# An image and expert block on one core: the first expert's rows awaited by whole pairs, and the last stretch's sums one image ahead

### What does this kernel compute?

```python
x = x + conv_ref(ln_c(x), ...)        # per image: 8 heads of attention over channels
t = to_tokens(x)                      # 16 x 1024 tokens of 128
xf = ln_t(t)
top_w, top_i = top_k(xf @ Wg + bg, 2) # two of E = 8 experts for each token
w = softmax(top_w)
for e in range(8):
    h = gelu(xf @ W1[e] + b1[e])      # 128 -> 512
    out += w_dense[:, e:e+1] * (h @ W2[e] + b2[e])
x = from_tokens(t + out)
```

### What was edited?

VectorE counts, before the last image's rows are placed, how many whole pairs expert 0 already has, and puts the count in a new column of the table. SyncE reads it; for a pair below the count it waits for images 0 to 14 alone, for any other for all 16, and so for the first pair of expert 1. In phase 3 VectorE sums the rows of image n + 1 before it adds the residual to image n.

```diff
--- before.py
+++ after.py
@@ -81,6 +81,8 @@
 BUFFERS = 8
 W_IMAGES = 4 * HID // TOKENS
 HALF_SENDS = SUBS // 2 * TOP
+LANDED = 16 * HALF_SENDS
+ALL_LANDED = LANDED * IMAGES // 2
 
 BACK = [(), (), (0, 1), (2, 3), (4, 5), (6, 7), (8, 9, 10, 11), (12, 13, 14, 15)]
 MASKED = -1e30
@@ -167,7 +169,9 @@
 
         counts, pairs = sb("counts", [P, E]), sb("pairs", [P, E])
         over = sb("over", [P, E, MOST])
-        table = sb("table", [P, 2 * E], I32)
+        table = sb("table", [P, 2 * E + 1], I32)
+        whole, whole_pairs = sb("whole", [P, 1]), sb("whole_pairs", [P, MOST])
+        whole_count = sb("whole_count", [P, 1])
 
         xg = sb2("xg", [P, SUBT, ROW])
         xh, xl = sb2("xh", [P, TILE], F32R), sb2("xl", [P, TILE], F32R)
@@ -210,7 +214,7 @@
             gram_done gram_ready gw_done gwk_ready wgw_ready scores_done ss_ready rlog_done rseed_ready rnewton qk_ready sct_ready scm_done
             smax_ready sbias_ready ex_ready srec_ready wouts_ready n_done n_ready m_done m_ready
             y_done x2_ready x2_turned stats2_done mom2_done var2_ready log2_done seed2_ready newton2 nb2_ready xf_ready
-            fold_steps lg_ready top_steps dtop_ready etop_ready ranks_done gate_steps rows_ready send_due
+            fold_steps whole_steps whole_ready lg_ready top_steps dtop_ready etop_ready ranks_done gate_steps rows_ready send_due
             ident_copied table_steps table_ready fill_ready
             xg_turned xh_ready xl_ready up_done gelu_done hi_by_act hi_by_vec lo_done down_done y_out y_turned
             marks_copied mark_steps y_scaled orow_ready copied masked z_added z_turned result_ready""".split()
@@ -348,6 +352,13 @@
                     return
                 pair = 0 if next_e > e else nc.s_assert_within(
                     g - next_g0 + 1, 1, MOST - 1, skip_runtime_bounds_check_because="an expert has MOST pairs at most")
+                if e == 0:
+                    if next_e == 0:
+                        rows_of_expert_0(pair)
+                    else:
+                        for par in range(2):
+                            for half in range(2):
+                                sp.wait_ge(rows_sent[par][half], ALL_LANDED)
                 for j in range(2):
                     if next_e > e and j == 0:
                         sp.wait_ge(filled[next_e], 16 * LEAST)
@@ -365,9 +376,16 @@
             lasts = last_turns(sp)
             for e in range(2):
                 fill_up(e)
-            for par in range(2):
+            sp.wait_ge(S["whole_ready"], 1)
+            whole_pairs_of_0 = sp.value_load(table[0:1, 2 * E:2 * E + 1], min_val=0, max_val=MOST)
+
+            def rows_of_expert_0(pair):
+
                 for half in range(2):
-                    sp.wait_ge(rows_sent[par][half], 16 * HALF_SENDS * IMAGES // 2)
+                    sp.wait_ge(rows_sent[0][half], ALL_LANDED)
+                    sp.wait_ge(rows_sent[1][half], (pair >= whole_pairs_of_0) * LANDED + (ALL_LANDED - LANDED))
+
+            rows_of_expert_0(0)
             sp.wait_ge(filled[0], 16 * LEAST)
             for j in range(2):
                 load_rows(0, 0, j)
@@ -1006,6 +1024,18 @@
                                      flat(w2h[:, e, :, :]).bitcast(F32), ALU.subtract).then_inc(S["w_lo"], 1)
                 return lo_step
 
+            def whole_pairs_before_last(n, par):
+
+                ve.wait_ge(S["gate_steps"], (IMAGES - 1) * GATE_STEPS)
+                ve.tensor_scalar(whole[:, :], free_row[:, 0:1], 1.0 - PAIR, None, ALU.add).then_inc(S["whole_steps"], 1)
+                ve.wait_ge(S["whole_steps"], 1)
+                ve.tensor_tensor(whole_pairs[:, :], whole[:, :].broadcast_to([P, MOST]), fulls[:, :], ALU.is_gt)\
+                  .then_inc(S["whole_steps"], 1)
+                ve.wait_ge(S["whole_steps"], 2)
+                ve.tensor_reduce(whole_count[:, :], whole_pairs[:, :], AX.X, ALU.add).then_inc(S["whole_steps"], 1)
+                ve.wait_ge(S["whole_steps"], 3)
+                ve.tensor_copy(table[:, 2 * E:2 * E + 1], whole_count[:, :]).then_inc(S["whole_ready"], 1)
+
             def expert_table():
 
                 now = lambda: ve.wait_ge(S["table_steps"], Step.at)
@@ -1103,7 +1133,8 @@
                 ve.memset(other_head[r, r], 0.0).then_inc(S["masked"], 1)
             ve.wait_ge(S["masked"], 1 + HG)
             ve.wait_ge(S["pool_consts"], POOL_CONSTS)
-            phase1(ve, chain, extra=[(place("nb1", 0) + 0.005, folded), (place("nb1", 0) + 0.01, constants), (place("ss", 0) - 0.01, softmax_constants)]
+            phase1(ve, chain, extra=[(place("nb1", 0) + 0.005, folded), (place("nb1", 0) + 0.01, constants), (place("ss", 0) - 0.01, softmax_constants),
+                                     (place("x2", IMAGES - 1) - 0.01, whole_pairs_before_last)]
                    + [(WEIGHTS_AT + e * HALF_PERIOD + WEIGHTS_LO, weight_lo(e)) for e in range(E)])
             expert_table()
             lasts = last_turns(ve)
@@ -1130,7 +1161,11 @@
             ve.sem_inc(S["z_added"], 2)
             ve.sem_inc(S["result_ready"], 2)
             ve.wait_ge(x2_back, 16 * IMAGES)
-            phase3(ve, z_add, result)
+            z_add(0, 0)
+            for n in range(IMAGES):
+                if n + 1 < IMAGES:
+                    z_add(n + 1, (n + 1) % 2)
+                result(n, n % 2)
 
 
         @block.gpsimd
```

### What did one profiled run look like?

The page is one execution under the profiler, slowest core; times in us unless marked ns, Lnnn a source line. Parts: engine busy times, 40 slices in busy tenths (PEclk is TensorE's granted clock), DMA queues, the critical chain, the costliest instruction groups (busy, mean ns, idle before and its releaser), DMA issues.

```text
span 938.0 us, 16820 instructions
## 1 busy us (share of the span) xinstructions
PE 720.5 (77%) x4193; PEld 661.2 (70%) x4193; DVE 658.4 (70%) x2132; ACT 534.7 (57%) x1195; POOL 557.4 (59%) x552
## 2 busy tenths in 40 slices
PE   5776757777677520299999999999999999993443
PEld 4665546555566410299999999999999999992332
DVE  3688888888878741177777787777777777772554
ACT  3556456565455410177777777777777777771000
POOL 1037777777777777356766666667666667674000
PEclk9889998999988765599999999999999999997555
DMA  5153635335333223222324252244325322524992
GB/s 193 39 179 101 210 120 167 120 123 183 105 120 119 95 75 124 64 65 80 121 84 160 76 162 85 84 153 123 129 80 198 86 80 77 172 66 172 416 401 113
DMA packets 53335, 124.78 MB, mean 133 GB/s; under 512 B 13081, under 2 KB 29250, under 8 KB 51234
## 3 DMA queue, kind: packets, MB, share of 16 engines
q1 hardware_dynamic: 29858, 77.09, 25.3%
q0 software_dynamic: 17088, 35.55, 11.0%
q10 hardware_dynamic: 6336, 11.54, 3.4%
HBM read 65.35 MB, written 58.79 MB: 132 GB/s over the span
## 4 chain that ended last, share of the span: by engine, by line
PE 56%; POOL 18%; DVE 10%; issue 10%; DMA 2%; ACT 2%; SPq 1%; POOLq 1%; DVEq 0%; ACTq 0%
POOL rows L1146 17%; PE pR L402 7%; PE pM L407 7%; PE pM L408 7%; PE pM L409 7%; PE pT L407 3%; PE pT L409 3%; PE pT L408 3%; PE pX L407 3%; PE pX L409 3%; PE pX L408 3%; PE pT L402 3%; DVE f_tm L1124 2%; PE pX L402 2%; DVE stats L781 2%
## 5 line engine op out<-in xcount | busy, mean ns | idle before, releaser
L1166 POOL DMA_INDIRECT outs<-y_tm,orow x276 | 305.8, 1108 | 164.2 <-DVE y_tm L1076 99.7
L1146 POOL DMA_INDIRECT rows<-f_tm,slot x256 | 247.7, 968 | 134.1 <-issue 78.7
L1048 DVE TENSOR_TENSOR hl<-t_cm,hh 128x768 fp32r<-128x768 f32 x184 | 176.8, 961 | 50.6 <-ACT hh L723 47.0
L407 PE MATMUL pM<-hh,weights 128*128 128x384 f32 x368 | 127.8, 347 | 0.0
L408 PE MATMUL pM<-hl,weights 128*128 128x384 f32 x368 | 123.9, 337 | 0.0
L409 PE MATMUL pM<-hh,weights 128*128 128x384 f32 x368 | 123.8, 336 | 0.0
L713 ACT ACTIVATE t_cm<-pT,cols 128x384 f32<-128x384 f32 x184 | 97.1, 579 | 38.3 <-PE pT L409 38.3
L713 ACT ACTIVATE t_cm<-pX,cols 128x384 f32<-128x384 f32 x184 | 97.1, 573 | 0.0
L723 ACT ACTIVATE hh<-t_cm 128x768 fp32r<-128x768 f32 x92 | 77.9, 847 | 30.2 <-PE pM L409 24.8
L1036 DVE TENSOR_TENSOR xl<-pR,xh 128x384 fp32r<-128x384 f32 x92 | 51.3, 557 | 50.6 <-ACT xh L704 49.6
L402 PE MATMUL pR<-ident,xg 128*128 128x128 f32 x276 | 47.0, 280 | 40.7 <-DMA xg<-rows 39.3
(11 more groups left out here) (186 smaller groups left out, 1637.2 us busy)
## 6 DMA issues: line engine op xcount, KB each, us to landing
xg<-rows SPq DMA_DIRECT2D x92, 198.0 KB
images<-in_x SPq DMA_DIRECT2D x32, 512.0 KB, 4.1
images<-outs SPq DMA_DIRECT2D x10, 1024.0 KB, 12.1
x2d<-images SPq DMA_DIRECT2D x16, 512.0 KB, 4.9
images<-x2d SPq DMA_DIRECT2D x16, 512.0 KB
out<-images ACTq DMA_DIRECT2D x16, 512.0 KB, 7.6
rows<-z SPq DMA_DIRECT2D x16, 396.0 KB, 3.4
z<-outs SPq DMA_DIRECT2D x6, 1024.0 KB, 10.1
```

The lines of the kernel that those rows point to most:

```text
L407: pe.matmul(dst, ah, bh, start=start, stop=False)
L1048: ve.tensor_tensor(hl[half][:, :], h[half][:, 0:HALF * TILE], hh[half][:, :].bitcast(F32), ALU.subtract)\
L1146: po.indirect_dma_start(rows[:, :], bass.IndirectOffsetOnAxis(ap=slot[par][:, k, s:s + 1], axis=0), f_tm[par][:, s, :], None).then_inc(row ...
L1166: po.indirect_dma_start(outs[:, :], bass.IndirectOffsetOnAxis(ap=orow[j][:, s:s + 1], axis=0), y_tm[j][:, s, :], None).then_inc(outs_sent[ ...
```

### How fast was the old version?

| what | value |
|---|---|
| time, median of 3 runs | 940.37 us (939.94 to 942.62) |
| the profiled execution's own time | 939.76 us |
| its span | 938.0 us |
| busy: PE, DVE, POOL, ACT | 77%, 70%, 59%, 57% |
| granted TensorE clock, mean | 0.883 of full speed |
| phase 2, first load's issue to the start of the last `outs` send | 388.28 to 855.81 us, 46 pairs |
| phase 3, first load's issue to the end | 858.11 to 938.0 us |

### Did it help?

Change in run time: -3.5%.

The changed kernel takes 907.42 us (median of 4 runs, 905.47 to 909.5) against 940.15 us of the kernel before in the same session: 0.9647 of it, with a 95% interval of 0.962 to 0.9674, so 32.7 us less. The forecast was 912 us, from 904 to 920.

A forecast was written before the change was run, and what follows sets the result against it. GpSimd's sends were taken to bound the stretch between images and expert pairs, DMA and then the VectorE-TensorE ring the last stretch. 940.4 - 14 - 14 = 912 us, range 904 to 920.

The forecast's parts named there:

- The first load's time: Between images and expert pairs: SyncE's first pair load needs image 14's sends alone and goes out at 368.7, 19.5 us earlier.
- let a send land 2.3 us after its start: Between the phases: a send lands about 2.3 us after its start, so image 14's last is there near 367.9.
- GpSimd still sends until 386.8, then reads eight table entries: Between the phases: GpSimd's reads follow its sends and take about 5.5 us, so its first output send starts near 392.5.
- a stall of 4 to 6 us: Early expert pairs: the second pair's scaling waits some 4 to 6 us for landed sends, and TensorE with it.
- 14 us net: Between images and expert pairs: gain left of the 19.5 us earlier first load after GpSimd's late reads and sends, about 14 us.
- strongest way to no gain: Expert pairs: GpSimd's late sends hold up many pairs and colliding loads and stores slow DMA, about 939 us; same time 0.02.
- the DMA would set the pace at 425 GB/s: Last stretch: with sums ahead, 25.2 MB at 425 GB/s take 59 us; the end comes near 924 instead of 938, 14 us.
- a ring of VectorE and TensorE: Last stretch before the change: after DMA, the ring VectorE, TensorE, VectorE sets the end; images take 4.5 us each.
- VectorE's own 2.4 us an image: Last stretch: summing an image ahead takes the ring down to VectorE's own two additions, about 2.4 us.

### Why was the prediction right in its direction and size, and where a step failed?

**The main cause: two waits went, and each is worth what its own stretch shows.** The first pair's load went out 12.83 us after the table of pairs was ready instead of 31.25, because it no longer waits for the last image's sixteen sends, which take GpSimd about 20 us. That is 18.4 us. Summing one image ahead cut the last stretch (phase 3, from its first load to the end) from 79.89 to 65.34 us, 14.55 us. With the earlier load alone the kernel took 923.51 us and kept a last stretch of 79.7 us. With the sums alone it took 924.80 us and had one of 65.1 us. The kernel before took 938.86 us beside both. So neither gain lives off the other.

**The first load's time was right, in part by luck.** It was forecast 19.5 us earlier, at 368.7, and came at 368.49, 19.8 us earlier. Only 18.4 us of that are the wait, since the table was also ready 1.37 us sooner. Relative to the table it came about 1 us later than forecast. The forecast let a send land 2.3 us after its start. Image 14's last send, begun at 364.27, landed at 368.43, 4.2 us after it, and SyncE's wait for that ended at 368.46. The list of SyncE's waits in the changed kernel (355 to 400 us: line, what ended the wait, us, times, longest) has it.

```profile
SPq L389 <- DMA rows<-f_tm,slot: 2.7, 1, 2.7
```

L389 is the line of the wait for expert 0's fill-up stores, but the same instruction waits for image 14's sends, and those two stores had landed by 365.78, before it began. So two errors nearly cancelled: the landing took 1.9 us more than was counted, and the send began 1.4 us sooner. The trace of the kernel before has the same slow landing: its image 14's last send began at 365.64 and landed at 369.76, 4.1 us after. In the changed kernel SyncE's four fill-up stores landed from 364.2 to 368.2; the sends begun at 361.75, 363.01 and 364.27 took 3.1 to 4.2 us to land, the one begun at 360.49 took 2.3. That the stores slowed the sends is likely from this, but no run shows it.

**The step that failed: "GpSimd still sends until 386.8, then reads eight table entries".** From it the prediction took 5.5 us of reads, a late first output send, a stall of 4 to 6 us, and so 14 us net. In the changed kernel the first output send comes 0.30 us after the last row send, and phase 2 ends 17.85 us earlier. The trace before had already shown why: the chain of waits between the phases (start us, us, what) has GpSimd's sequencer reading the table, "POOLq L254", in the middle of the sends.

```profile
371.65 0.02 issue
371.68 0.51 POOLq L254
...
376.40 0.02 POOLq L254
...
385.54 0.30 issue
385.84 2.28 DMA rows<-f_tm,slot
```

The reads ran from 371.68 to about 376.4 us, while sends were worked off until 386.8. At 371.68 twelve sends had yet to start: (385.84 - 371.95) / 1.26 + 1. The sequencer had put them all in the queue and gone on. The Trainium skill, page "Advanced Engine Details and Errata", section "Sequencer and Instruction Queues", says that engine instructions wait in a queue while the sequencer goes on to control instructions; the trace agrees. The same section gives GpSimd's queue a depth of 8; the twelve sends here are more than that, and the measurement decides.

**What hung on that step exists, but was sized too high.** When GpSimd was made to wait for its sends to land before it read, the first output send started 8.17 us after the last row send's end. VectorE waited 5.30 us for a buffer, and the span grew by 4.9 us, to 910.5. So the stall that the prediction feared exists, but only if the reads come late. Its size of 4 to 6 us is not confirmed: the 4.9 us belong to a first output send at 395.03, 2.5 us later than the 392.5 that the prediction reckoned with, because the landing was waited for as well. At 392.5 the same wait would have been about 2.8 us (estimate: 5.30 - 2.5). Its "strongest way to no gain", many pairs held up, did not come about even then: the delay was settled by the fourth pair.

**The last stretch came out as summed: 14.55 us against 14.** The forecast said that with the sums ahead the DMA would set the pace at 425 GB/s. The changed kernel holds 411 to 425 GB/s until 893 us, and VectorE waits 1.33 us an image for a load. With half of each result stored, 4.2 MB less, the stretch fell by another 7.9 us to 57.4; a ring of VectorE and TensorE would not have noticed. VectorE's own 2.4 us an image was never reached, since a load and a store take 3.7 us. The Trainium skill, page "DMA: Bandwidth & Descriptors", section "Where 436 GB/s comes from", puts the ceiling of the 16 ports at 435 GB/s; the 425 GB/s here lies just under it.

**What the forecast left out.** Phase 2, the experts' pairs, was itself 1.9 us longer than before (471.8 against 469.8 us). With the earlier load alone it was 2.9 us longer (472.7), with the sums alone 0.3 (470.2). The loss is spread over the 46 pairs: the output sends are 19.5 us early at the third pair and 17.8 at the last. With half of each result stored, which changes nothing ahead of the last stretch, it was 3.4 us longer (473.2). So the three kernels with the early load and unhindered reads lie at 471.8 to 473.2 us, and the two without it at 469.8 and 470.2, with one profile of each. The added waits of SyncE are in expert 0's pairs alone, while the lead shrinks to the last pair, which speaks against them; what the cause is stays open. So does the reason why the table was ready sooner, by 0.6 to 1.4 us in all four kernels that count expert 0's pairs.

Together: 912 was forecast and 907.4 measured. Of the 4.6 us between, 3.9 are in the end of phase 2 (17.85 us earlier instead of 14). The prediction had taken 5.5 us of the 19.5 off for the late reads and their stall; that loss never came, and phase 2's own 1.9 us, which it had at nothing, took part of it back.

### What carries over to other kernels?

An engine and its sequencer can be at different places in the program: before charging register reads to the end of a backlog, look in the chain of waits for when the sequencer did them. Where a consumer needs only part of what a semaphore counts, a count computed one step ahead can let it start on that part; here sixteen sends of 1.26 us came off the path. And when two engines hand one image back and forth, issuing the next image's first step ahead of this image's last takes out a whole leg; the gain ends where the bytes begin, so work out the DMA's floor (here 3.7 us an image against 4.5) first.

### What did the hardware show that was not expected?

GpSimd's sequencer ran at least twelve indirect DMAs ahead of the engine, and eight register reads, 4.7 us in all, vanished behind them. Made serial, they and the landing of the sends left GpSimd idle for 8.17 us. A row send begun while four stores of 396 KB were on their way landed 4.2 us after its start, where 2.3 us were usual. With loads and stores both queued, one core's DMA held, as forecast, 424 to 425 GB/s for more than 30 us (861 to 893).
